# Projecting queries, keys and values for four batches at a time, and attention from spilled copies

## The chip, the cores and the metric

One core of a Trainium2 chip runs the whole program. The metric is the device time of one execution in microseconds. TensorE (PE) multiplies matrices, VectorE (DVE), ScalarE (ACT) and GpSimd (POOL) work element by element, and SyncE (SP) issues the transfers. Each engine takes its instructions strictly in the order in which they are written; engines wait for each other by semaphores.

## What is computed

The inputs are `x` and `ctx`, 8 batches of 128 rows and 512 columns, in float32. Two layers follow each other, each an attention-like block and a feed-forward block.

```python
# layer 0, x normalised first (p, g and t are 128x128 maps over the rows)
att = sum over a group of (Wp @ ln(x)) * (Wg @ ctx)
y   = groupnorm(Wz_grouped @ (att * (Wt @ ctx)))      # 8 groups of 16 rows
x1  = x + ctx + y
x2  = x1 + ln(x1) @ (weight_q * scales).T + bias
# layer 1, 16 query heads, 4 key/value heads, head size 96
hidden = concat([ctx, ln(x2)], axis=1)                # 256 tokens a batch
q = (ln(x2) @ Wq.T); k = hidden @ Wk.T; v = hidden @ Wv.T
out = softmax(q k / sqrt(96)) v                       # 128 x 256 scores a head
x3 = x2 + out @ Wo.T
result = x3 + fake_quant(fake_quant8(ln(x3)) @ fake_quant8(kernel) + bias)
```

## The kernel before, in words

**Splitting.** Products that need float32 accuracy are made from a rounded high part and a low remainder. `products` issues, for each pair of 128-row chunks, high by high, high by low and low by high: 3 matmuls in place of 1. So every projected tile is read out of PSUM twice: ScalarE copies it (high part), VectorE subtracts that copy from the tile (low part). GpSimd makes the low parts of the weights, 1024 columns in an instruction.

**Phase 1** (layer 0, all batches) has its own block. TensorE makes `p`, `g` and `z` for each batch, then group sums, transposes of the normalised rows, and `ffn` (12 matmuls of 512 columns a batch). Group statistics go round VectorE, TensorE (`group_sums`, `deviation_sums`) and GpSimd (`inverse_root`). The result `x2` goes to DRAM.

**Phase 2** (layer 1) is a second block. Its body is a hardware loop over batches, software-pipelined by hand: `heads(b, n)` does groups 2 and 3 of batch `b` and everything that follows the softmax, and fills the gaps on TensorE with the projections of batch `n = b + 1`; `project(n, b, f)` merges batch `b` with the output weights, finishes the projections of `n`, starts its scores for groups 0 and 1, and runs the feed-forward of `b`. A *group* is one key/value head with its 4 query heads: 4 heads x 3 matmuls of 256 columns for the scores (`head_scores`), 8 transposes of 128x128 (`prob_transpose`), 6 matmuls of 512 columns (`attend`), 9 of 512 columns (`merge`). There are 32 groups in all.

A batch's projections are: keys, 4 heads x 12 matmuls with 256 columns, weights of 96 columns standing (48 in all); queries, 3 x 12 matmuls of 512 columns, which come out with tokens on the partitions and so take 16 more transposes (`query_transpose`); values, 2 x 12 matmuls of 384 columns. Queries, keys and values stay in SBUF.

**Softmax.** VectorE takes the row maxima of four heads at once (`maxima`, 1024 columns), ScalarE does four exponentials with sums (`exps`), VectorE inverts the sums and multiplies each head's 256 columns by its own scalar, in four instructions (`scale_probs`, L1271). Two buffers hold the probabilities. Of each group's output, a fourth head is moved to other partitions by three small transfers (`move`), and `merge` needs them.

**Order.** Nothing is scheduled by a program: the order on each engine is the order of the calls in its function. SP has one queue; a wait on it holds up every transfer behind it.

## Time and profile before

| what | value |
|---|---|
| time of three executions | 482.56, 483.03, 484.94 us (median 483.03) |
| the profiled execution | span 481.1 us from first to last instruction; its time with what lies round the span was not taken |
| busy, share of the span | PE 425.8 us (89%), DVE 349.8 us (73%), ACT 211.8 us (44%), POOL 152.7 us (32%) |
| granted TensorE clock, mean | 0.950 of full speed |
| moved by DMA | 29.64 MB, mean 62 GB/s |

The shares are averages over stages that differ: 99 us of phase 1, 25 us until the loop runs, six turns of the loop, and the last two batches. A busy TensorE may still be slow: the line PEclk says at which clock.

### The profile page before, as it was taken

What the parts mean: (1) busy time and instruction counts of PE and PEld (TensorE: products, weight loads), DVE (VectorE), ACT (ScalarE), POOL (GpSimd) and SP (SyncE); (2) the same over time, 40 slices, a digit from 0 to 9 for tenths busy, and PEclk for the clock granted to TensorE, in tenths of its full rate; (3) what the DMA queues carried; (4) which work ended last, traced back from release to release, by engine and by line L of the source; (5) the groups of instructions that cost most, each with busy time, mean ns of one, the idle gap of its engine ahead of it and who ended that gap; (6) DMA issues with size and microseconds to landing.
All of it is one profiled execution on the core that took longest, in us unless ns stands there. A gap on an engine that the chain in (4) does not pass through costs nothing.

```text
span 481.1 us, 7430 instructions
## 1 busy us (share of the span) xinstructions
PE 425.8 (89%) x2395; PEld 353.8 (74%) x2402; DVE 349.8 (73%) x702; ACT 211.8 (44%) x559; POOL 152.7 (32%) x135
## 2 busy tenths in 40 slices
PE   2971777779999999999999999999999999999952
PEld 1431555578988988898888888888988898798740
DVE  6889799946854994499459746963895499557667
ACT  1436155154751564167326632662465156555300
POOL 3956819729201170126003400520160117000010
PEclk9995777989999999999999999999999999999995
DMA  8869201030020003000300030012002100210101
GB/s 276 290 242 429 123 22 66 22 110 2 0 81 19 2 3 102 15 0 8 108 4 0 11 109 0 0 29 91 0 0 82 38 0 1 69 31 0 27 8 44
DMA packets 22848, 29.64 MB, mean 62 GB/s; under 512 B 3248, under 2 KB 14128, under 8 KB 22576
## 3 DMA queue, kind: packets, MB, share of 16 engines
q1 hardware_dynamic: 22832, 29.45, 18.3%
q8 instruction: 8, 0.13, 0.1%
q14 instruction: 8, 0.07, 0.0%
HBM read 22.09 MB, written 4.19 MB: 55 GB/s over the span
## 4 chain that ended last, share of the span: by engine, by line
PE 50%; DVE 21%; issue 3%; ACT 3%; POOL 1%; DVEq 0%; POOLq 0%; ACTq 0%
PE psum L122 10%; PE psum L124 10%; PE psum L123 10%; PE psum L1501 5%; DVE probs L1271 4%; PE psum L1524 4%; PE psum L1522 4%; PE psum L1523 4%; ACT probs L1125 2%; DVE small L874 2%; DVE neg_max L1261 2%; PE psum L1477 2%; DVE q_t L1248 1%; DVE val L1248 1%; DVE p_t L1248 1%
## 5 line engine op out<-in xcount | busy, mean ns | idle before, releaser
L1031 POOL TENSOR_SCALAR var_eps<-mv 128x1 f32<-128x1 f32 x15 | 3.3, 223 | 199.7 <-DVE mv L1328 100.2
L1125 ACT ACTIVATE probs<-psum,neg_max 128x256 f32<-128x256 f32 x128 | 58.8, 484 | 14.0 <-DVE neg_max L1261 14.0
L1248 DVE TENSOR_TENSOR p_t<-psum,p_t 128x512 fp32r<-128x512 f32 x64 | 41.0, 681 | 28.8 <-ACT p_t L1135 28.8
L122 PE MATMUL psum<-w_hi,hid 128*128 128x512 f32 (+1 forms) x160 | 59.2, 370 | 0.0
L124 PE MATMUL psum<-w_hi,hid 128*128 128x512 f32 (+1 forms) x160 | 59.1, 370 | 0.0
L123 PE MATMUL psum<-w_lo,hid 128*128 128x512 f32 (+1 forms) x160 | 58.9, 368 | 0.0
L1135 ACT CAST p_t<-psum 128x512 fp32r<-128x512 f32 x64 | 34.4, 590 | 46.4 <-PE psum L124 36.8
L1271 DVE TENSOR_SCALAR probs<-probs,rinv 128x256 f32<-128x256 f32 x128 | 49.3, 446 | 1.1
L122 PE MATMUL psum<-hid,w_hi 128*96 128x256 f32 x128 | 37.7, 294 | 4.2 <-PEq L264 4.2
L1261 DVE TENSOR_REDUCE neg_max<-psum 128x4 f32<-128x1024 f32 x32 | 38.9, 1214 | 1.2 <-PE psum L124 0.8
L1172 ACT ACTIVATE probs<-psum 128x512 f32<-128x512 f32 x24 | 14.4, 598 | 57.6 <-PE psum L124 57.6
L122 PE MATMUL psum<-k_t,q_t 96*128 96x256 f32 x128 | 38.8, 303 | 0.7
L1522 PE MATMUL psum<-w_hi,o_t 128*128 128x512 f32 x96 | 38.1, 396 | 0.0
L1524 PE MATMUL psum<-w_hi,o_t 128*128 128x512 f32 x96 | 37.5, 390 | 0.0
L1523 PE MATMUL psum<-w_lo,o_t 128*128 128x512 f32 x96 | 37.5, 390 | 0.0
L1501 PE MATMUL psum<-ident,probs 128*128 128x128 f32 x256 | 34.4, 275 | 2.6 <-DVE p_t L1248 2.6
L123 PE MATMUL psum<-hid,w_hi 128*96 128x256 f32 x128 | 36.6, 286 | 0.0
L124 PE MATMUL psum<-hid,w_lo 128*96 128x256 f32 x128 | 36.5, 285 | 0.0
L123 PE MATMUL psum<-k_t,q_t 96*128 96x256 f32 x128 | 36.2, 283 | 0.0
L124 PE MATMUL psum<-k_t,q_t 96*128 96x256 f32 x128 | 36.1, 282 | 0.0
L122 PEld LDWEIGHTS psum<-w_hi,hid 128*128 128x128 f32 x160 | 30.1, 188 | 4.7 <-DVE q_t L1248 0.2
L1501 PEld LDWEIGHTS psum<-ident,probs 128*128 128x128 f32 x256 | 28.9, 140 | 6.1 <-DVE p_t L1248 3.9
(179 smaller groups left out, 1071.9 us busy)
## 6 DMA issues: line engine op xcount, KB each, us to landing
w_raw<-in_weights SPq DMA_DIRECT2D x9, 512.0 KB, 9.0
w_raw<-in_weights SPq DMA_DIRECT2D x1, 3072.0 KB, 15.8
o_t<-o_move SPq DMA_DIRECT2D x96, 32.0 KB, 1.9
xs<-in_x SPq DMA_DIRECT2D x8, 256.0 KB, 5.2
cs<-in_ctx SPq DMA_DIRECT2D x8, 256.0 KB, 5.1
ctx_raw<-in_ctx_t SPq DMA_DIRECT2D x8, 256.0 KB, 3.0
x_scratch<-xs SPq DMA_DIRECT2D x8, 256.0 KB, 2.0
x_next<-x_scratch SPq DMA_DIRECT2D x8, 256.0 KB, 2.6
```

Source lines behind the costliest of these rows:

```text
L122: nc.tensor.matmul(out, lh, rh, start=(i == 0), stop=False)
L123: nc.tensor.matmul(out, lh, rl, start=False, stop=False)
L124: last = nc.tensor.matmul(out, ll, rh, start=False, stop=(i == n - 1))
L1125: ins = nc.scalar.activation(probs[:, g % 2, h * S:(h + 1) * S], scores(g)[:, h, :], ACT.Exp, bias=neg_max[:, g % 2, h:h + 1], accum_out=r ...
L1135: nc.scalar.copy(p_t[:, HI, c, :], psum[:, PT_BANK[c], :]).then_inc(pt_hi, 1)
L1248: nc.vector.tensor_tensor(dst, src, high.bitcast(F32), ALU.subtract).then_inc(sem_out, 1)
L1261: nc.vector.tensor_reduce(neg_max[:, g % 2, :], scores(g), AX.X, ALU.max, negate=True)\
L1271: ins = nc.vector.tensor_scalar(at, at, rinv[:, g % 2, h:h + 1], None, ALU.mult)
L1501: ins = nc.tensor.transpose(psum[:, PT_BANK[c], h * P:(h + 1) * P], probs[:, g % 2, at:at + P], ident[:])
L1522: nc.tensor.matmul(psum[:, bank, :], oh, wh, start=first, stop=False)
L1523: nc.tensor.matmul(psum[:, bank, :], oh, wl, start=False, stop=False)
L1524: ins = nc.tensor.matmul(psum[:, bank, :], ol, wh, start=False, stop=last)
```

## The change

Both phases become one block without hardware loops. What it does:

- **Projections in units.** Four batches (a *quad*) are projected together: one *unit* is 12 matmuls of 512 columns with the four batches' tokens as the moving columns (`K`: 3 units for the context half and 3 for the latent half of a quad, `Q`: 12), or a `V` unit of one batch half (12 of 384 columns). There are 52 units: 14 for the context of both quads, then 19 and 19 for the latent halves. Weights are standing, so that queries and keys come out with head dimensions on the partitions; the 128 `query_transpose` calls' matmuls go, and 384 key matmuls of 256 columns become 144 of 512.
- **Context units run inside phase 1**, between its transposes and `ffn`. Three PSUM banks and four SBUF slots (`SLOTS`) carry them: ScalarE high part, VectorE low part, then `spill` on SP writes the slot to DRAM, and ScalarE may not refill a slot before its spill has landed (`slot_out`).
- **Attention** is unrolled over 32 groups `j`. Queries, keys and values of a batch are reloaded from DRAM (`load_qk`, `load_v`) into one of two buffers. `head_scores(j + 2)` is issued two groups ahead; there are three buffers of probabilities.
- **Scaling**: one `tensor_tensor` over 1024 columns per group, with the four inverse sums broadcast, takes the place of the four `tensor_scalar`.
- **Feed-forward of batch b - 2** is spread over the four groups of batch b on VectorE; `dense_transpose` and `dense` sit behind groups 2 and 3 on TensorE.
- All weight splitting of phase 1 is on GpSimd (before, two pieces were on VectorE).

```diff
+QUAD = 4
+QUADS = B // QUAD
+TOK = QUAD * P
+HEADS = B * KV
...
+PROJ_BANK = (5, 6, 7)
...
+SLOTS = 4
...
+CTX_UNITS = [[(kind, q, CTX, n) for kind, count in (("K", 3), ("V", QUAD)) for n in range(count)]
+             for q in range(QUADS)]
+LAT_UNITS = [[(kind, q, LAT, n) for kind, count in (("Q", 12), ("K", 3), ("V", QUAD)) for n in range(count)]
+             for q in range(QUADS)]
+PROJ = CTX_UNITS[0] + CTX_UNITS[1] + LAT_UNITS[0] + LAT_UNITS[1]
...
+                def spill(first, last):
+
+                    for u in range(first, last):
+                        kind, q, half, n = PROJ[u]
+                        slot, b = u % SLOTS, q * QUAD
+                        sp.wait_ge(proj_lo, u + 1)
...
+                        for rows, dims, head in ((slice(0, HD), slice(0, HD), c),
+                                                 (slice(HD, P), slice(32 * c, 32 * c + 32), 3)):
+                            where = q_dram[b:b + QUAD, dims, g, head] if kind == "Q" else \
+                                k_dram[b:b + QUAD, dims, head, half]
+                            sp.dma_start(where.rearrange("b d p t -> d b (p t)"),
+                                         stage[slot][rows].rearrange("r b p t -> r b (p t)").bitcast(F32))\
+                                .then_inc(slot_out[slot], 16)
...
+                sp.wait_ge(x2_stored, 16 * B)
+                sp.wait_ge(lat_done, B)
+                sp.wait_ge(z_mm, B)
+                sp.wait_ge(sum_done, B)
+                sp.dma_start(o_raw[:], w_o).then_inc(o_in, 16)
+                spills_landed(LAT_END[0])
+                load_qk(0)
+                spill(LAT_END[0] + 2, LAT_END[1] - 4)
+                load_v(0)
+                spill(LAT_END[1] - 4, LAT_END[1])
+                load_qk(1)
+                load_v(1)
...
+                def scale_probs(j):
+                    v.wait_ge(inv_done, j + 1)
+                    nc.vector.tensor_tensor(probs[j % 3][:], probs[j % 3][:],
+                                            rinv[j % 2][:].unsqueeze(2).to_broadcast([P, G, 2 * P]), ALU.mult)\
+                        .then_inc(scaled, 1)
...
-                def scale_probs(b, g):
-
-                    v.wait_ge(exp_done, upto(b, KV, g + 1))
-                    nc.vector.reciprocal(rinv[:, g % 2, :], rsum[:, g % 2, :]).then_inc(inv_done, 1)
-                    v.wait_ge(inv_done, upto(b, KV, g + 1))
-                    for h in range(G):
-                        at = probs[:, g % 2, h * S:(h + 1) * S]
-                        ins = nc.vector.tensor_scalar(at, at, rinv[:, g % 2, h:h + 1], None, ALU.mult)
-                    ins.then_inc(scaled, 1)
...
+                for j in range(HEADS):
+                    b, g = divmod(j, KV)
+                    if g == 0 and b >= 2:
+                        residual(b - 2)
+                    if j + 1 < HEADS:
+                        inverse_sums(j + 1)
+                        scale_probs(j + 1)
+                    if g == 0 and b >= 3:
+                        dense_scaled(b - 3)
+                    if j + 2 < HEADS:
+                        maxima(j + 2)
+                    pt_low(j)
+                    if b >= 2:
+                        if g == 0:
+                            dense_statistics(b - 2)
+                        if g == 1:
+                            dense_normal(b - 2)
+                        if g == 2:
+                            quantise_in(b - 2)
+                    if g == 1 and b >= 3:
+                        scale_out(b - 3)
+                    if j >= 1:
...
+                def project(first, last):
+
+                    for u in range(first, last):
+                        kind, q, half, n = PROJ[u]
+                        if u >= 3:
+                            pe.wait_ge(proj_lo, u - 2)
+                        if u == 0:
+                            pe.wait_ge(kv_split[LO], KV_UNITS)
+                        if half == CTX:
+                            pe.wait_ge(ctx_split[LO], 2 * q + 2)
+                        else:
+                            pe.wait_ge(tr_lo, turned("l", q * QUAD + QUAD - 1) + 1)
+                        if kind == "Q" and n == 0 and q == 0:
+                            pe.wait_ge(q_split[LO], Q_UNITS)
+                        tokens = (hid_hi[q], hid_lo[q])
+                        if kind == "V":
+                            pairs = [([h[:, k, n * P:(n + 1) * P] for h in tokens],
+                                      [w[:, k * 2 * HKV + HKV:(k + 1) * 2 * HKV] for w in (kv_hi, kv_lo)])
+                                     for k in range(KC)]
+                            products(nc, bank(PROJ_BANK[u % 3], HKV), pairs).then_inc(proj_mm, 1)
+                            continue
+                        weights, cols = ((q_hi, q_lo), HQ) if kind == "Q" else ((kv_hi, kv_lo), 2 * HKV)
+                        pairs = [([w[:, k * cols + n * P:k * cols + (n + 1) * P] for w in weights],
+                                  [h[:, k, :] for h in tokens]) for k in range(KC)]
+                        products(nc, bank(PROJ_BANK[u % 3]), pairs).then_inc(proj_mm, 1)
...
-                def heads(b, n):
-                    head_scores(b, 2)
-                    prob_transpose(b, 0)
-                    head_scores(b, 3)
-                    if n is None:
-                        pe.wait_ge(kt_lo, upto(b, 2, 1))
-                        merge(b - 1, 0)
-                    prob_transpose(b, 1)
-                    attend(b, 0)
-                    if n is not None:
-                        keys(n, 0)
-                    else:
-                        merge(b - 1, 1)
-                    prob_transpose(b, 2)
-                    attend(b, 1)
-                    if n is not None:
-                        queries(n, 0, b)
-                    else:
-                        merge(b - 1, 2)
-                    prob_transpose(b, 3)
-                    attend(b, 2)
-                    if n is not None:
-                        queries(n, 1, b)
-                        query_transpose(n, 0, b)
-                    else:
-                        merge(b - 1, 3)
-                    attend(b, 3)
-
-                def dense_transpose(b, bank=WO_BANK):
+                def dense_transpose(b, j):
...
-                def project(n, b, f, merging=True):
-                    if merging:
-                        pe.wait_ge(kt_lo, upto(n, 2, 1))
-                        pe.wait_ge(wo_lo, O_UNITS)
-                        merge(b, 0)
-                        merge(b, 1)
-                    query_transpose(n, 1, b)
-                    if merging:
-                        merge(b, 2)
-                        merge(b, 3)
-                    queries(n, 2, b)
-                    values(n, 0)
-                    query_transpose(n, 2, b)
-                    query_transpose(n, 3, b)
-                    head_scores(n, 0)
-                    if merging:
-                        dense_transpose(b)
-                    head_scores(n, 1)
-                    if merging:
-                        dense(b)
-                    keys(n, 1)
-                    values(n, 1)
-                    if f is not None:
-                        lat_transpose(f, b)
...
-                with pe.Fori(0, B - 2) as b:
-                    heads(b, b + 1)
-                    project(b + 1, b, b + 2)
...
+                for j in range(HEADS):
+                    b, g = divmod(j, KV)
+                    if j + 2 < HEADS:
+                        head_scores(j + 2)
+                    prob_transpose(j)
+                    if b >= 1:
+                        merge(b - 1, g)
+                    if j >= 1:
+                        attend(j - 1)
+                    if g == 2 and b >= 2:
+                        dense_transpose(b - 2, j)
+                    if g == 3 and b >= 2:
+                        dense(b - 2, j)
+                attend(HEADS - 1)
```

**TensorE, in the middle of a batch's groups.** Before, in the loop: the transposes of a group's probabilities, `attend` (`p_t`, `val`), then the next batch's queries (`w_hi`, `hid`).

```order
L1501 MATMUL psum<-ident,probs 128x128 x3
L1496 REGISTER_ALU
L1501 MATMUL psum<-ident,probs 128x128 [waits pt_lo]
L1501 MATMUL psum<-ident,probs 128x128 x3
L122 MATMUL psum<-p_t,val 96x512 [waits o_lo,pt_lo]
L123 MATMUL psum<-p_t,val 96x512
L124 MATMUL psum<-p_t,val 96x512
L122 MATMUL psum<-p_t,val 96x512
L123 MATMUL psum<-p_t,val 96x512
L124 MATMUL psum<-p_t,val 96x512
L122 MATMUL psum<-w_hi,hid 128x512 [waits exp_done]
L123 MATMUL psum<-w_lo,hid 128x512
```

After, in the second group of a batch: transposes, then at once `merge` (`o_w_hi`, `o_t`), then `attend`.

```order
L1313 MATMUL psum<-ident,probs_105 128x128 [waits pt_lo]
L1313 MATMUL psum<-ident,probs_105 128x128 x3
L1340 MATMUL psum<-o_w_hi,o_t_116 128x512 [waits moved10]
L1341 MATMUL psum<-o_w_lo,o_t_116 128x512
L1342 MATMUL psum<-o_w_hi,o_t_116 128x512
L1340 MATMUL psum<-o_w_hi,o_t_116 128x512 [waits moved11]
L1341 MATMUL psum<-o_w_lo,o_t_116 128x512
L1342 MATMUL psum<-o_w_hi,o_t_116 128x512
L1340 MATMUL psum<-o_w_hi,o_t_116 128x512 [waits moved12]
L1341 MATMUL psum<-o_w_lo,o_t_116 128x512
L1342 MATMUL psum<-o_w_hi,o_t_116 128x512
L75 MATMUL psum<-p_t_106,val_101 96x512 [waits o_lo,v_in0,pt_lo]
```

The projection's matmuls have gone from between the groups; the merge stands there.

**VectorE, in attention.** Before (`neg_max` is `maxima`, `p_t` the low part, `o_t` and `o_move` the output's low part):

```order
L1261 TENSOR_REDUCE neg_max<-psum 128x4 [waits s_mm]
L1267 RECIPROCAL rinv<-rsum 128x4 [waits exp_done]
L1271 TENSOR_SCALAR probs<-probs,rinv 128x256 [waits inv_done]
L1271 TENSOR_SCALAR probs<-probs,rinv 128x256 x3
L1248 TENSOR_TENSOR p_t<-psum,p_t 128x512 [waits pt_hi] x2
L1281 TENSOR_TENSOR o_t<-psum,o_t 96x384 [waits o_hi]
L1248 TENSOR_TENSOR o_move<-psum,o_move 96x128
```

After, one whole group, here the third of a batch, with the quantisation of `work` (`quantise_in`) ahead of the output's low part:

```order
L936 RECIPROCAL small_all<-small_all 128x4 [waits exp_done]
L940 TENSOR_TENSOR probs_104<-probs_104,small_all 128x1024 [waits inv_done]
L931 TENSOR_REDUCE small_all<-psum 128x4 [waits s_mm]
L947 TENSOR_TENSOR p_t_106<-psum,p_t_106 128x512 [waits pt_hi] x2
L976 TENSOR_SCALAR work<-work,small_all 128x512 [waits f_step]
L978 TENSOR_SCALAR work<-work 128x512 [waits f_step]
L982 TENSOR_SCALAR xq<-work 128x512 [waits xqt_mm,f_step]
L954 TENSOR_TENSOR o_t_115<-psum,o_t_115 96x512 [waits o_hi]
```

The scaling is one instruction, and `xq` is made behind the low parts of the probabilities.

**GpSimd, in the opening.** Before, the second half of phase 1 (`w_lo` is a weight's low part; `biases` adds `ffn_bias_sb`):

```order
L262 TENSOR_TENSOR w_lo<-w_raw,w_hi 128x1024 [waits unit_hi]
L318 TENSOR_SCALAR var_eps<-mv 128x2 [waits ln1_mv]
L320 TENSOR_TENSOR rstd<-var_eps,minus_half 128x2 [waits pool_step]
L318 TENSOR_SCALAR var_eps<-mv 128x2 [waits ln1_mv]
L320 TENSOR_TENSOR rstd<-var_eps,minus_half 128x2 [waits pool_step]
L341 TENSOR_TENSOR xs<-xs,ffn_bias_sb 128x512 [waits ln1_done] x4
L366 TENSOR_TENSOR hid<-ctx_raw,hid 128x4x128 [waits ctx_hi]
L262 TENSOR_TENSOR w_lo<-w_raw,w_hi 128x1024 [waits unit_hi] x2
L372 TENSOR_SCALAR var_eps<-mv 128x1 [waits lat_step]
L375 TENSOR_TENSOR rstd<-var_eps,minus_half 128x1 [waits lat_eps]
L262 TENSOR_TENSOR w_lo<-w_raw,w_hi 128x1024 [waits unit_hi] x3
```

After, from the first root of the latent rows to the biases of the second quad:

```order
L392 TENSOR_SCALAR small_all<-mv 128x2 [waits lat_mv]
L394 TENSOR_TENSOR small_all<-small_all 128x2 [waits pool_step]
L423 TENSOR_TENSOR q_lo<-q_raw,q_hi 128x1024 [waits q_high]
L392 TENSOR_SCALAR small_all<-mv 128x2 [waits lat_mv]
L394 TENSOR_TENSOR small_all<-small_all 128x2 [waits pool_step]
L423 TENSOR_TENSOR q_lo<-q_raw,q_hi 128x1024 [waits q_high] x2
L392 TENSOR_SCALAR small_all<-mv 128x2 [waits ln1_mv]
L394 TENSOR_TENSOR small_all<-small_all 128x2 [waits pool_step]
L423 TENSOR_TENSOR q_lo<-q_raw,q_hi 128x1024 [waits q_high]
L392 TENSOR_SCALAR small_all<-mv 128x2 [waits ln1_mv]
L394 TENSOR_TENSOR small_all<-small_all 128x2 [waits pool_step]
L423 TENSOR_TENSOR q_lo<-q_raw,q_hi 128x1024 [waits q_high] x2
```

The six low parts of the query weights (`q_lo`) now stand between four inverse roots that wait for VectorE's statistics (`lat_mv`, `ln1_mv`), and the first query unit on TensorE waits for all six (`q_split`).

## Rows read from the trace of the kernel before

**Rows 1.** The profile's page: TensorE's busy time, and its granted clock in 40 slices.

```profile
PE 425.8 (89%) x2395; PEld 353.8 (74%) x2402; DVE 349.8 (73%) x702; ACT 211.8 (44%) x559; POOL 152.7 (32%) x135
PEclk9995777989999999999999999999999999999995
```

**Rows 2.** Windows: start:end, us; busy time and instructions by engine, clock, DMA share, GB/s.

```profile
0.00:34.00 34.00, 24.38 (x54) 10.64 (x54) 25.30 (x60) 9.20 (x15) 21.60 (x28) 1.00 0.82 280
34.00:99.00 65.00, 38.44 (x145) 29.27 (x146) 59.74 (x87) 26.66 (x46) 42.02 (x32) 0.76 0.34 135
219.00:265.00 46.00, 45.31 (x276) 39.34 (x278) 32.67 (x70) 21.72 (x64) 11.85 (x11) 1.00 0.11 31
450.00:481.00 31.00, 15.92 (x69) 10.54 (x68) 21.10 (x47) 3.42 (x8) 2.80 (x5) 0.78 0.08 26
```

**Rows 3.** TensorE's timeline in the loop: start, duration (us), instruction.

```profile
260.46 0.38 PE L122 MATMUL psum<-k_t,q_t 96*128 96x256 f32 x1
...
261.99 1.04 PE L1501 MATMUL psum<-ident,probs 128*128 128x128 f32 x8
...
267.34 0.28 PE L122 MATMUL psum<-hid,w_hi 128*96 128x256 f32 x1
...
270.15 1.03 PE L1501 MATMUL psum<-ident,probs 128*128 128x128 f32 x8
270.95 0.48 PE L122 MATMUL psum<-p_t,val 128*96 128x512 f32 x1
...
272.42 0.39 PE L122 MATMUL psum<-w_hi,hid 128*128 128x512 f32 x1
...
275.15 1.03 PE L1501 MATMUL psum<-ident,probs 128*128 128x128 f32 x8
```

**Rows 4.** TensorE's timeline in phase 1, round a wait.

```profile
63.56 0.79 PE L803 MATMUL psum<-ffn_hi,ln_t 128*128 128x512 f32 x1 [4.30 <-DVE ln_t L543]
...
67.99 0.43 PE L804 MATMUL psum<-ffn_lo,ln_t 128*128 128x512 f32 x1
```

**Rows 5.** VectorE's timeline: loop, and at 94 us the 1024-column subtraction.

```profile
94.27 1.21 DVE L262 TENSOR_TENSOR w_lo<-w_raw,w_hi 128x1024 fp32r<-128x1024 f32 x1
...
256.30 2.04 DVE L1271 TENSOR_SCALAR probs<-probs,rinv 128x256 f32<-128x256 f32 x4
...
265.93 1.21 DVE L1261 TENSOR_REDUCE neg_max<-psum 128x4 f32<-128x1024 f32 x1
...
268.46 1.28 DVE L1248 TENSOR_TENSOR p_t<-psum,p_t 128x512 fp32r<-128x512 f32 x2
...
271.21 1.14 DVE L1271 TENSOR_SCALAR probs<-probs,rinv 128x256 f32<-128x256 f32 x4
...
290.94 0.69 DVE L1324 TENSOR_TENSOR x_cur<-psum,x_cur 128x512 f32<-128x512 f32 x1 [2.91 <-PE psum L1524]
...
296.64 0.43 DVE L1343 TENSOR_SCALAR xq<-work 128x512 bf16<-128x512 f32 x1
...
302.07 2.03 DVE L1271 TENSOR_SCALAR probs<-probs,rinv 128x256 f32<-128x256 f32 x4
```

**Rows 6.** GpSimd's timeline: phase 1, then the loop.

```profile
47.75 2.35 POOL L262 TENSOR_TENSOR w_lo<-w_raw,w_hi 128x1024 fp32r<-128x1024 f32 x1
...
52.85 4.99 POOL L341 TENSOR_TENSOR xs<-xs,ffn_bias_sb 128x512 f32<-128x512 f32 x4
...
63.33 0.71 POOL L320 TENSOR_TENSOR rstd<-var_eps,minus_half 128x2 f32<-128x2 f32 x1
...
256.11 1.28 POOL L1053 TENSOR_TENSOR work<-work,bias_q 128x512 f32<-128x512 f32 x1 [8.14 <-DVE work L1349]
...
262.57 2.00 POOL L1058 TENSOR_SCALAR work<-work,small 128x512 f32<-128x512 f32 x1
...
269.09 1.30 POOL L1067 TENSOR_TENSOR x_cur<-work,x_cur 128x512 f32<-128x512 f32 x1
```

**Rows 7.** DMA issues: count, KB each, median us to landing.

```profile
ctx_raw<-in_ctx_t SPq DMA_DIRECT2D x8, 256.0 KB, 3.0
```

More of the change, by code:

```diff
@@ L390, in _ @@
[L390 to L402 removed]
+                ln_root(3, ln0_mv, ln0_rstd)
@@ L414, in dense_high, with context_high @@
-                def dense_high(first, last):
-                    for k in range(first, last):
+                        act.wait_ge(arrived[u], 16)
+                        nc.scalar.copy(chunk(dst, u), chunk(raw, u)).then_inc(split[HI], 1)
+                def context_high(i):
+                    act.wait_ge(ctx_in[i], 16)
+                    for half in range(2):
+                        at = slice(2 * half, 2 * half + 2)
+                        nc.scalar.copy(hid_hi[i][:, at], hid_raw[i][:, at]).then_inc(ctx_split[HI], 1)
@@ L755, in p_and_g @@
[L755 to L763 removed]
+                            pe.wait_ge(wzt_out, 1)
+                        pe.wait_ge(pz_out, b + 3 if b < QUAD else b + 7)
```

1988 lines of the change are left out of this document (945 added, 1043 removed).

## The prediction

> **What bounds the kernel now.** I read the page first, for where TensorE works and at which clock: it is busy 89% of the span, and from the fourteenth slice on it has the full clock, while before that the clock dips to 5 to 7 tenths [rows 1]. The windows then say which limit holds where [rows 2]. In a turn of the loop TensorE is busy 45.31 of 46 us at full clock, VectorE 32.67: TensorE bounds the loop, and a turn takes 302.07 - 256.30 = 45.77 us [rows 5]. From 34 to 99 us TensorE is busy only 38.44 of 65 us, at 0.76 of the clock, and VectorE 59.74: there a chain of statistics through VectorE and GpSimd bounds. The last 31 us are again a chain (TensorE 15.92). So there are two things to win: columns on TensorE in the loop, and idle TensorE in phase 1.
>
> **Less work on TensorE.** Paces at full clock are start to start in the timeline [rows 3]: 12 score matmuls 261.99 - 260.46 = 1.53 us; 24 key matmuls 270.15 - 267.34 = 2.81; 8 transposes 0.80; `attend` 272.42 - 270.95 = 1.47; 12 matmuls of 512 columns 2.73. So 9 of 512 (`merge`) take 2.05, and 12 of 384 (values), by their columns, 2.05. Projections of a batch before: keys 5.62, queries 8.19, values 4.10, 16 transposes 1.60 = 19.5 us. After: 36 `K` and `Q` units x 2.73 + 16 `V` units x 2.05 = 131.1 us, 16.4 a batch. TensorE is relieved of 8 x 3.1 = 25 us; anything beyond that must come from filling its idle time.
>
> **The opening.** I walk its chain with GpSimd's prices [rows 6]: 1024 columns 2.35 us, 512 columns 4.99 / 4 = 1.25, a root 1.2 (estimate: its power takes 0.71, a short addition and a hand-over stand ahead of it). `p`, `g` and `z` end near 34 us as before. The first unit needs the context (the last of 5.4 MB at 280 GB/s [rows 2], some 19 us, plus issue and landing 3: near 22), two low halves of it and three of the weights, with a sum and a root between them: 5 x 2.35 + 1.25 + 1.3 = 14.3 us and the copies ahead, so 39.5. Three units run to 50. VectorE's `turned_low("x", 0)` stands behind `normalise(1)`, whose root stands behind four `dense_low`: 56.5, and `ffn(0)` waits for it. TensorE then works to 70.3. `deviation_sums(1)` stands behind `ffn(2)`; only then come the root and, behind it on GpSimd, the last context half, so unit 7 starts at 74.5. The second group norm on VectorE delays the latent rows 2 and 3 to 92; context units last until 101. The first query unit needs all six `q_lo`, and the last two of them stand behind a root that waits for `x1_statistics(3)` at 102: 102 + 1.2 + 2 x 2.35 = 108. GpSimd's own work up to there is 13 x 2.35 + 20 x 1.25 + 9 x 1.2 = 66 us; the rest of its 96 us since 12 us is waiting, and it is the least certain part.
>
> From 108 us TensorE has 24 `Q`, 6 `K` and 8 `V` units, four `ffn`, eight turns (0.4 each), the kernel's scales (2.2) and two groups of scores: 30 x 2.73 + 8 x 2.05 + 4 x 2.73 + 3.2 + 2.2 + 3.1 = 117.7 us. After a wait it restarts slowly: behind 4.30 us of idling ten matmuls took 67.99 - 63.56 = 4.43 us, twice their 2.28 [rows 4], so 2 us more. With 3 us for late latents and spills the last unit ends at **231 us**.
>
> **The spills.** Each is 512 KB. A 256 KB transfer in short rows landed in 3.0 us [rows 7], so 3.0 (both halves at once) to 6.0 us. A slot comes round every 4 x 2.73 = 10.9 us, less 1.3 for the two copies: 9.6 us of cover. Without cover each unit costs a quarter of the excess. The output weights and the first reload (5.4 MB) are ahead of one spill: 19 us at 280 GB/s, where slots and banks cover 7 x 2.73 = 19. I take nothing beyond the 3 us above.
>
> **The scaling.** Nothing in the trace is a broadcast multiply. The nearest row is the 1024-column subtraction of two SBUF tiles, 1.21 us; the four separate scalings took 1.14 undisturbed and 2.04 and 2.03 beside GpSimd's addition [rows 5, 6]. Bounds are 1.14 and 2.04; I take 1.21. Alone this edit is worth +0.07 x 32 = 2 us of VectorE, hidden or not, and its gain can only be in the disturbed groups.
> The Trainium skill ("VectorE: DVE Perf Modes", "The perf-mode tier table") speaks against it: a two-tensor operation in float32 has no doubled rate, a scalar one has, and by its formula 1024 columns take 1.22 us. The trace agrees (1.21), so by the rule the sum stays as it is, with a small loss per undisturbed group.
>
> **Attention.** TensorE per group: 1.53 + 0.80 + 2.05 + 1.47 = 5.85 us; a batch 23.4, with the dense transposes and products 1.3 more, 24.7. VectorE per group: inverse 0.2, scaling 1.21, maxima 1.17, two low parts 1.2 [rows 5], output's low part 0.6: 4.4, so 17.6 a batch. The feed-forward took from 290.94 to 296.64 + 0.43 = 297.07, of which 1.1 was waiting for the root: 5.0; with `dense_scaled` 0.7 and `scale_out` 1.3 it is 7.0. Together 24.6: the two engines tie. But VectorE's share is uneven: groups 0 and 1 have 6.7 and 7.4 us. It can trail, for the next transposes want its results some 3 us later, but `xq` ends 5.2 us into group 2, behind a lag of 2.8, at 8.0, and TensorE's `dense_transpose` wants it at 5.85. Nothing else fills the 2.2 us: **27 us a batch**. Behind `dense_transpose` in the order stand the next scores, so all of the next group slips with it.
> Batch 0 has no merge, but its third group waits for `load_qk(1)`, issued after the last unit (2.3 MB, 9 us): 18. Batch 1: 23.5; batch 2: 25.5; five at 27; 2 less for the end without scores: **200 us**.
>
> **The tail.** Before, the last group's end to the last instruction took some 28 us of the window from 450 [rows 2]. After, `dense_scaled(6)` waits for `quantise_out(5)` on GpSimd, and `residual(7)` stands behind it on VectorE; the same again for batch 7. A `quantise_out` took 269.09 + 1.30 - 262.57 = 7.8 us [rows 6]. It adds 6: **34 us**.
>
> Sum: 231 + 200 + 34 = 465 us against the span of 481.1, so 16 us less. The median lies 1.9 us above that span; 483.0 - 16 = **467 us**. A measurement tells about 0.5% (2.4 us) from no change.
>
> **The rivals.**
> *TensorE stays fed.* If GpSimd waits 12 us and not 30, the first query unit starts at 90 and the units end at 213; if `xq` is in time, a batch takes 24.9 and attention 190; tail 31: 434, so 436. For it: the orders are interleaved closely, and each of my waits is small. Against: `q_lo` behind two roots, `xq` so late in its group. Chance 0.25.
> *VectorE sets the pace, slower than before.* GpSimd and VectorE get in each other's way: 2.04 against 1.14 us beside an addition [rows 5, 6]. GpSimd is busy 10 us a batch. If all it overlaps takes 1.8 times, scaling, normalising and quantising grow by some 5 us and the lag carries over: 31 us a batch, and 8 us more in the opening, whose work is now all on GpSimd: 467 + 5 x 4 + 8 = 495 at the most; it decides from 29.1 us a batch on, 467 + 5 x 2.1 + 8 = 485.5. Against: beside GpSimd's scalar operation the loss was small. Chance 0.2.
> The Trainium skill ("GPSIMD Engine Reference", "Specifications") has the rule: the engines share SBUF interfaces, with contention when VectorE has two SBUF inputs or a doubled rate; the broadcast multiply is of the first kind, the four old ones of the second, so the edit doesn't leave it.
> *Spills are late.* Landing in 11.5 us, the cycle of four slots gives (11.5 - 9.6) / 4 = 0.5 us a unit, 38 units: 18 us, 485; no change to speak of. Against: half the bandwidth is free. Chance 0.1.
> My forecast: 0.45, by itself 452 to 480.
>
> **How the numbers follow.** The range takes in the fed case and the weaker part of the slow one: 436 to 489. Faster: 0.44 of the forecast's 0.45, all 0.25 and a little of the spills: 0.71. Same: 0.07. Slower: 0.22.
>
> **What would show it.** Units end near 231, with idle TensorE at 34 to 40, 70 to 75, 88 to 91 and 101 to 108 and half clock behind them; transposes of `xq` waiting 2 us for VectorE; a scaling of 1.2 us; batches 27 us apart; 34 us behind the last group. It is wrong if ScalarE waits for DMA at its copies, or if VectorE idles more than 3 us a batch while TensorE does not wait.

## The result

The changed kernel took **510.8 us** (median of 4 runs, 508.1 to 513.3) against 482.8 (482.5 to 484.9) for the kernel before on the same chip: ratio 1.058, 95% interval 1.053 to 1.062. It is slower by 28 us. The prediction was 467 (436 to 489), so it was wrong in sign, and 44 us off. The profiled execution has a span of 511.5 us.

The page of the changed kernel, lines as in [rows 1], then its DMA traffic:

```profile
PE 413.0 (81%) x2027; PEld 332.0 (65%) x2034; DVE 330.4 (65%) x556; ACT 193.4 (38%) x487; POOL 137.7 (27%) x128
PEclk9989798885999998969985999998899999898895
DMA packets 42750, 78.32 MB, mean 153 GB/s; under 512 B 4833, under 2 KB 30049, under 8 KB 40673
```

TensorE is busy 13 us less than in [rows 1], and it is idle for 98 us of the span, where it was 55. (It was to save 25 us of work; the lower clock, 0.913 in the mean against 0.950, hides the rest. The best kernel below, at 0.969, is busy 395.0 us, 31 less.) The other engines have less to do too. So the loss is in waits, and in the half clock behind them. Which waits, the table of TensorE's waits says (line, what it waited for: us in all, times, longest):

```profile
PE psum L1351 <- DVE xq L982: 22.0, 8, 7.6
PE psum L1219 <- DVE t L757: 12.9, 3, 7.4
PE psum L75 <- issue: 10.2, 2, 9.7
PE psum L1176 <- DVE t L757: 7.9, 1, 7.9
PE psum L75 <- DVE stage L862: 7.6, 1, 7.6
PE psum L75 <- POOL q_lo L423: 7.2, 1, 7.2
PE psum L1313 <- DVE yout L988: 6.7, 5, 1.3
PE psum L75 <- POOL hid_lo L429: 4.1, 1, 4.1
PE psum L1270 <- DVE k_max L871: 2.3, 1, 2.3
```

Three of these have their like in the kernel before, where TensorE waits 8.7 and 6.9 us for `t` and 6.2 for `xq` in the tail: the wait for `t` at L1176, the first one at L1219 (5.3), and the 7.6 us for `xq` in the tail. The other large ones are places in the new order. The 9.7 us for `issue`, which names no releaser, end at 272.7, just as the last part of `load_qk(1)` has landed (272.6). The windows (columns as in [rows 2]) show the stages:

```profile
0.00:34.00 34.00, 21.31 (x45) 8.83 (x46) 21.87 (x54) 11.04 (x17) 17.26 (x21) 0.99 0.93 332
34.00:99.00 65.00, 49.64 (x206) 38.95 (x204) 44.22 (x73) 25.31 (x41) 41.94 (x34) 0.89 0.34 109
200.00:220.00 20.00, 17.73 (x73) 13.59 (x71) 3.36 (x5) 5.65 (x13) 2.39 (x1) 0.98 0.99 288
220.00:240.00 20.00, 14.63 (x52) 11.79 (x53) 9.76 (x10) 8.61 (x12) 13.77 (x5) 0.74 0.80 247
365.00:393.00 28.00, 24.42 (x149) 20.16 (x149) 23.23 (x41) 14.74 (x45) 6.25 (x7) 1.00 0.45 124
480.00:511.00 31.00, 13.52 (x59) 8.85 (x58) 19.96 (x44) 1.75 (x3) 11.17 (x14) 0.79 0.15 49
```

From 34 to 99 us TensorE does 11 us more than before [rows 2]: that part of the idea works. A batch of attention, 365 to 393, has 24.4 us of TensorE in 28. The DMA engines are full from 200 to 220, and from 220 to 240 the clock is 0.74 in the mean.

Set against the prediction's own landmarks (us; the last column is `all_groups_23`, the best kernel of the experiments, 457.9 us):

| | predicted | changed kernel | all changes, groups 2 and 3 |
|---|---|---|---|
| first Q unit starts | 108 | 120.3 | 103.6 |
| from there to the end of the last unit | 123 | 135.9 | 122.3 |
| attention, up to the start of the last `attend` | 200 | 224.7 | 198.1 |
| from there to the end | 34 | 30.7 | 30.6 |
| sum (span) | 465 | 511.5 | 454.6 |

The four differences, 12.3 + 12.9 + 24.7 - 3.3, are the 46.5 us between the predicted span and the measured one. The first three each got experiments.

### The profile page after: what moved, and what is told of

It is laid out like the page before. It is cut to its first block, busy times and chain, and to the rows that moved or that the text cites. A ratio compares the mean times of both kernels' runs of the same rounds, so it can differ in the third digit from the quotient of the medians.

```text
span 511.5 us, 6013 instructions
## 1 busy us (share of the span) xinstructions
PE 413.0 (81%) x2027; PEld 332.0 (65%) x2034; DVE 330.4 (65%) x556; ACT 193.4 (38%) x487; POOL 137.7 (27%) x128
## 4 chain that ended last, share of the span: by engine, by line
PE 40%; DVE 32%; DMA 8%; ACT 7%; issue 5%; POOL 4%; SPq 2%; ACTq 0%; DVEq 0%
PE psum L75 8%; PE psum L77 8%; PE psum L76 8%; DVE probs L940 5%; DMA q_scratch<-stage 4%; DVE small_all L931 4%; DVE p_t L947 3%; PE psum L1313 3%; ACT probs L618 2%; DVE o_t L954 2%; DMA q_t<-q_scratch 2%; ACT o_t L634 2%; DVE small_all L909 2%; DVE t L757 2%; DVE xs L826 2%
## 5 line engine op out<-in xcount | busy, mean ns | idle before, releaser
L618 ACT ACTIVATE probs<-psum,small_all 128x256 f32<-128x256 f32 x128 | 59.1, 478 | 29.7 <-DVE small_all L931 29.7
L627 ACT CAST p_t<-psum 128x512 fp32r<-128x512 f32 x64 | 35.3, 590 | 56.5 <-PE psum L1313 56.5
L75 PE MATMUL psum<-hid_hi,q_hi 128*128 128x512 f32 x96 | 41.6, 433 | 14.8 <-DVE stage L862 7.6
L954 DVE TENSOR_TENSOR o_t<-psum,o_t 96x512 fp32r<-96x512 f32 x32 | 21.8, 682 | 37.5 <-ACT o_t L634 37.5
L931 DVE TENSOR_REDUCE small_all<-psum 128x4 f32<-128x1024 f32 x32 | 39.0, 1218 | 9.2 <-PE psum L77 9.0
L1340 PE MATMUL psum<-o_w_hi,o_t 128*128 128x512 f32 x96 | 42.0, 437 | 0.3 <-DVE x2c L960 0.3
L76 PE MATMUL psum<-hid_lo,q_hi 128*128 128x512 f32 x96 | 40.0, 417 | 0.0
L940 DVE TENSOR_TENSOR probs<-probs,small_all 128x1024 f32<-128x1024 f32 x32 | 39.2, 1225 | 1.1
L77 PE MATMUL psum<-hid_hi,q_lo 128*128 128x512 f32 x96 | 39.9, 415 | 0.0
L1342 PE MATMUL psum<-o_w_hi,o_t 128*128 128x512 f32 x96 | 38.5, 401 | 0.0
L1341 PE MATMUL psum<-o_w_lo,o_t 128*128 128x512 f32 x96 | 38.4, 400 | 0.0
L75 PEld LDWEIGHTS psum<-k_t,q_t 96*128 96x128 f32 x128 | 25.5, 199 | 12.8 <-issue 11.0
```

What stands on the lines that cost most here:

```text
L75: nc.tensor.matmul(out, lh, rh, start=(i == 0), stop=False)
L76: nc.tensor.matmul(out, lh, rl, start=False, stop=False)
L77: last = nc.tensor.matmul(out, ll, rh, start=False, stop=(i == n - 1))
L618: ins = nc.scalar.activation(probs[j % 3][:, h, :], scores(j)[:, h, :], ACT.Exp, bias=neg_max[j % 2][:, h:h + 1], accum_out=rsum[j % 2][:, ...
L627: nc.scalar.copy(p_t[j % 2][:, HI, c, :], bank(PT_BANK[c])).then_inc(pt_hi, 1)
L931: nc.vector.tensor_reduce(neg_max[j % 2][:], scores(j), AX.X, ALU.max, negate=True)\
```

## The experiments

The theory: the loss is the order of the queues in three stretches, and each stretch's share comes back when its order is mended. The rivals: VectorE (its scaling, or its sharing with GpSimd) or the DMA traffic itself is the limit, and then waits only move. Each run was timed beside the kernel before, on one chip, but not all on the same one; medians of this kernel before were 481.8 to 482.6. The changed kernel itself was timed once, so a gain against its 510.8 us is a difference between chips, and one or two us of it mean little.

### The scaling, alone

`four_scalings` is the changed kernel with

```
-  nc.vector.tensor_tensor(probs[j % 3][:], probs[j % 3][:], rinv[j % 2][:].unsqueeze(2).to_broadcast(...), ALU.mult)
+  for h in range(G):
+      at = probs[j % 3][:, h, :]
+      ins = nc.vector.tensor_scalar(at, at, rinv[j % 2][:, h:h + 1], None, ALU.mult)
```

> The changed kernel with the one broadcast multiplication per group taken back to four multiplications by a column, as before. Theory (VectorE is idle some 8 us a batch in this loop and its scaling isn't what TensorE waits for; GpSimd works little there): within 2 us of 510.8, with VectorE's scaling 1.15 us where GpSimd is still and up to 2 us where it works. Rival (the broadcast multiplication is what keeps the loop at 28 us or better): slower by over 3 us, by up to 32 x 0.8 = 26.

512.2 us (508.5 to 513.1) against 510.8: no difference that the runs can tell. `before_broadcast` makes the opposite edit in the kernel before:

> The kernel before with the broadcast multiplication alone. VectorE's scaling falls from 49.3 us in all to 39. Theory (the kernel before isn't paced by that scaling): 480 to 484.5, no change that can be measured. Rival (part of the saving lies on the path, as the 2.0 us scalings stand ahead of a transposition that TensorE waits for): 473 to 479.

478.3 us (477.6 to 480.2), ratio 0.992, 0.990 to 0.994. The theory failed here and the rival's range held: a small true gain of 4 us. The groups of VectorE's lines (busy, mean ns), first the changed kernel, then the kernel before with the broadcast, then the changed kernel with four:

```profile
L940 DVE TENSOR_TENSOR probs<-probs,small_all 128x1024 f32<-128x1024 f32 x32 | 39.2, 1225 | 1.1
```

```profile
L1270 DVE TENSOR_TENSOR probs<-probs,rinv 128x1024 f32<-128x1024 f32 x32 | 47.3, 1479 | 1.1
```

```profile
L942 DVE TENSOR_SCALAR probs<-probs,small_all 128x256 f32<-128x256 f32 x128 | 40.2, 377 | 1.1
```

So the operation costs 1.23 us undisturbed. In the kernel before, where GpSimd works beside it, it averages 1.48 us against 1.54 for four (49.3 us in 32 groups), and a turn of the loop goes from 45.77 [rows 5] to 45.11 us (298.73 - 253.62, starts of two such scalings). In the changed kernel GpSimd is mostly still at those times, and the two forms cost nearly the same, 1.23 and 40.2 / 32 = 1.26 us. Beside GpSimd the broadcast isn't spared: in the kernel before the slowest took 2.18 us. Why a saving of 0.06 us a group on VectorE gives 0.66 us a turn stays open: in the trace a wait of TensorE of 0.40 us a turn for `p_t` (L1501) is gone and one of 0.26 us for `k_t` is new, which is 0.14 of it. The scaling isn't part of the loss.

### The output weights

`o_early` takes the 3 MB load out from behind unit 34 and spreads it:

```
+  for u in range(O_UNITS):
+      sp.dma_start(chunk(o_raw, u), chunk(w_o, u)).then_inc(o_in[u], 16)
+      spill(27 + u, 28 + u)
...
-  sp.dma_start(o_raw[:], w_o).then_inc(o_in, 16)
```

> The changed kernel with its output weights loaded in six parts of 0.5 MB, one behind each of the spills of units 27 to 32, instead of 3 MB at once behind unit 34. Theory (one bulk load and the reload of batch 0, 4.9 MB ahead of one spill in the same queue, kept the staging slots full and stopped TensorE for 7.65 us at 225.4, with a low clock behind it): that wait and ScalarE's 4.24 and 9.43 us behind it go, the last unit ends 9 to 13 us earlier, and the time is 498 to 502. Rival (the units of the second four are late for another cause, their own split on VectorE and ScalarE): the wait of 7.65 us goes, but less than 3 us comes back.

505.5 us (504.0 to 508.3): 5 back, not 9 to 13. TensorE's wait for `stage` was gone, but its wait for `k_max` had grown. In the changed kernel, then in this one:

```profile
197.35 1.11 PE L1270 MATMUL psum<-ident,k_max 128*128 128x128 f32 x4 [2.29 <-DVE k_max L871]
225.37 0.79 PE L75 MATMUL psum<-hid_hi,q_hi 128*128 128x512 f32 x1 [7.65 <-DVE stage L862]
```

```profile
202.48 1.11 PE L1273 MATMUL psum<-ident,k_max 128*128 128x128 f32 x4 [6.31 <-DVE k_max L874]
```

The dense weights (1 MB) now stood in the queue behind the last part. `o_kmax` asks for them two units later:

```
-  project(LAT_END[0], LAT_END[0] + 3)
+  project(LAT_END[0], LAT_END[0] + 5)
   kernel_maxima_rows()
```

and likewise on VectorE and ScalarE.

> As the kernel with the output weights in six parts, and the dense layer's maxima, their transposition, spread and rounding each two units later. Theory (the six parts brought 5 us and not 9 to 13, since the dense weights' load then came behind one of them and TensorE stood 6.3 us for k_max): that wait is under 1 us, and the time is 497 to 501. Rival (the parts cost bandwidth that the spills need, wherever they stand): 503 to 506, with a new wait for stage or for the reload of batch 0.

498.4 us (496.8 to 501.8). The wait is 1.6 us, the first Q unit to the last takes 123.05 us in place of 135.9, and 12.4 us are back: nearly all of the second row of the table.

### The reload of batch 1

`load1_early` issues it when the last reader of its space, the last Q unit, is done:

```
-  spill(LAT_END[0] + 2, LAT_END[1] - 4)
+  spill(LAT_END[0] + 2, LAT_END[1] - 7)
+  load_qk(1)                      # waits for proj_mm LAT_END[1] - 7, before LAT_END[1]
```

with `load_v(0)` and `load_v(1)` two and four units on.

> The changed kernel with the reloads of batch 1 issued when the last Q unit is done, between the spills of the last seven units, in place of behind the last unit. Theory (TensorE's 9.7 us wait for the scores of batch 1 at 272.7 is the 2.4 MB reload that is issued at 257.6 behind everything): the wait falls under 2 us, the half clock behind it goes, batches 0 and 1 take 42 to 45 us in place of 53, and the time is 499 to 503. Rival (the reloads delay the last spills, which then stop TensorE in the last units as the output weights did): a wait of 5 us or more for stage in the last seven units and 507 to 511.

506.2 us (504.1 to 507.8): 4.6 back, three short of the theory's range. The 9.7 us wait is gone and no wait for `stage` came in the last seven units, so the rival falls; batches 0 and 1 take 47.3 us in place of 52.9, not 42 to 45. TensorE's waits there are now these:

```profile
260.90 1.07 PE L1315 MATMUL psum<-ident,probs 128*128 128x128 f32 x8 [2.12 <-issue]
...
268.59 1.17 PE L1315 MATMUL psum<-ident,probs 128*128 128x128 f32 x8 [0.59 <-DVE p_t L949]
271.14 0.44 PE L75 MATMUL psum<-p_t,val 128*96 128x512 f32 x1 [1.38 <-DVE o_t L956]
276.76 0.44 PE L75 MATMUL psum<-p_t,val 128*96 128x512 f32 x1 [1.38 <-DVE o_t L956]
```

In batch 0 there is no merge to cover the hand-overs from ScalarE to VectorE; that this is what makes the batch long is argued from these rows, no run tests it.

### The opening

`opening_order` changes GpSimd's order (the context's low part and `q_lo` ahead of roots that wait for VectorE) and lets ScalarE split all query weights before `y_normal(1)`.

> The changed kernel with only the opening's orders changed: ScalarE splits all query weights before it waits for the second group statistics, and GpSimd takes the context's low part, two of the query weights' low parts and the root of batches 2, 3 ahead of what waits for VectorE. Theory (the three waits of TensorE between 77 and 120 us, 4.1 for hid_lo, 7.4 for t and 7.2 for q_lo, come of work queued behind roots on GpSimd): the first Q unit starts at 104 to 110 in place of 120.3 and the time is 496 to 502. Rival (GpSimd and VectorE take their time from each other, so earlier low parts only stretch VectorE's normalisations from 1 to 3 us or more): first Q unit at 116 or later, time over 506.

501.6 us (499.9 to 502.3): the time is in the theory's range, the first Q unit, at 113.6, lies between the two. TensorE's wait for the latent rows 2 and 3 had grown from 7.4 to 10.5 us, because `second_sum(3)` stood on VectorE behind a split that waited for ScalarE's `y_normal(1)`. `opening_two` adds

```
+  second_sum(3, 4)
+  x2_statistics(1)
   group_affine(1)
   projected(7, 8)
-  second_sum(3, 4)
   turned_low("l", 0, 1)
-  x2_statistics(1)
+  normalise(1, lat_rstd, lat_done)
```

moves `y_normal(1)` two units on, and lets GpSimd wait for `lat_done` before the bulk of `q_lo`.

> As the kernel with the opening's new order, and further: batch 3's second sum, its statistics and its normalisation stand ahead of the second group's affine and of the splits that wait for ScalarE, ScalarE's normal of the second four comes two units later, and GpSimd splits the query weights only when VectorE has normalised batches 2 and 3. Theory (the 10.5 us wait for t at 101.7 is VectorE's and ScalarE's order behind the second group's statistics): turns of latent rows 2 and 3 at 89 to 93, first Q unit at 102 to 106, time 488 to 495. Rival (the second four's chain, pushed back, comes late for unit 15 instead): first Q unit as said, but a new wait for t of 5 us or more by 125 us, and 496 to 502.

491.5 us (490.3 to 493.0): 19 us back in all, 17.1 of them at the first Q unit, which starts at 103.2. The rival's wait didn't come. `opening_ungated` takes only that last wait out again:

```
-  pool.wait_ge(lat_done, QUAD)
   low(q_split, q_raw, q_hi, q_lo, 1, 5)
```

> As the kernel with the opening's second order, but GpSimd doesn't wait for VectorE's normalisation of batches 2 and 3 before it splits the query weights. Theory (VectorE's normalisation out of and into SBUF shares something with GpSimd's work and loses all of it while GpSimd runs): the normalisation at 87.6 takes 3 to 5 us in place of 1.00 for its pair, the turns of latent rows 2 and 3 come 2 to 4 us later, and the time is within 3 us of 491.5, since the query weights are then ready earlier. Rival (the slow normalisations of the opening have another cause, such as the DMA traffic): it stays at 1.0 us, and the first Q unit starts 2 us earlier.

495.7 us (493.5 to 497.3): 4 us slower for a wait less, a little beyond the 3 that the theory allowed. But the first Q unit starts at 104.7, only 1.5 us later. Another 2.5 us of the 4.3 between the two profiled spans lie in batches 3 to 7 of the attention, whose code is the same: they take 145.6 us against 143.0 in `opening_two`, as the clock fell to half in one more of them. So 1.5 us is what the wait is shown to be worth. VectorE's and GpSimd's timelines (start, duration), with the wait:

```profile
87.60 1.00 DVE L754 TENSOR_SCALAR t<-xs,mv,small_all 128x512 f32<-128x512 f32 x2
...
89.71 4.71 DVE L823 TENSOR_TENSOR xs<-xs,t 128x512 f32<-128x512 f32 x2
...
88.67 10.33 POOL L423 TENSOR_TENSOR q_lo<-q_raw,q_hi 128x1024 fp32r<-128x1024 f32 x4 [1.86 <-DVE t L754]
```

and without:

```profile
86.97 0.68 DVE L843 TENSOR_TENSOR hid_lo<-psum,hid_hi 128x512 fp32r<-128x512 f32 x1
87.57 4.37 DVE L753 TENSOR_SCALAR t<-xs,mv,small_all 128x512 f32<-128x512 f32 x2
...
86.76 10.16 POOL L423 TENSOR_TENSOR q_lo<-q_raw,q_hi 128x1024 fp32r<-128x1024 f32 x4
```

The same two normalisations take 1.00 or 4.37 us, by whether GpSimd is at work; an operation with one input in PSUM, in the row above, keeps its 0.68; GpSimd's four take 2.5 to 2.6 each in the mean, against 2.35 [rows 6]. TensorE then stood 3.0 us at 93.3, for `hid_lo` behind it on VectorE. So the opening's 12 us come back by order, with sharing as a second, smaller price that the order decides.
The Trainium skill ("SBUF — State Buffer", "SBUF: two separate sides") calls the pair of ports an exclusive lock that the first to start holds for its whole instruction, for a VectorE operation in a doubled rate or with two SBUF inputs. The trace agrees: the two operations took 1.87 and 2.57 us where alone each took 0.54, and they ended 0.3 us behind the ends of GpSimd's first and second subtraction, so each lost most of what was left of the one that ran when it started, 1.3 and 2.0 us.

### The attention

`attn_order` changes VectorE's order alone:

```
   if g == 0 and b >= 3: dense_scaled(b - 3)        # was behind the scaling
   ...
   maxima(j + 2)
+  if g == 2 and b >= 2: quantise_in(b - 2)         # was behind pt_low
   pt_low(j)
```

and `scale_out(b - 3)` goes from group 1 into group 0.

> The changed kernel with VectorE's order alone changed in the attention: the dense layer's scaled output goes ahead of residual and scaling in a batch's first group, the scale of the output into that group's idle 1.7 us, and the quantised input ahead of the probabilities' low parts in the third group. Theory (the loop is paced by TensorE's own 24.7 us a batch plus two waits for VectorE's order, 2.18 and 1.33 us a batch): batches 3 to 6 take 25 to 26 us in place of 28.1, the half clock behind the 2.2 us waits goes too, and the time is 489 to 498. Rival (VectorE's own work paces the loop, so waits only move to other rows): 506 to 511, with new waits of TensorE for p_t or probs.

500.1 us (495.7 to 500.8): 10.7 back, above the theory's range. The wait for `yout` is gone; TensorE's other wait is 1.8 us, now for `p_t`, and batches take 26.2 and 27.8 us in turn, the longer ones with a stretch at half clock. VectorE works without a gap from group 0 to group 2, so I tried the maxima last in group 2:

```
-  maxima(j + 2)
   if g == 2 and b >= 2: quantise_in(b - 2)
   pt_low(j)
+  maxima(j + 2)
```

> As the kernel with VectorE's new order in the attention, and the maxima of a batch's third group behind its low parts. Theory (VectorE works without a gap from the first to the third group of a batch, and TensorE's last wait of 1.8 us there is for the low part behind 1.2 us of maxima): that wait falls under 0.7 us, batches 3 to 6 take 24.7 to 25.5 us, and the time is 491 to 497. Rival (the exponentials of the group after come late then, and TensorE waits for them or for the scaled probabilities): 499 to 504.

516.7 us (512.7 to 518.0), and the rival was right, by another engine than I had thought of. TensorE's rows of one batch:

```profile
385.15 0.38 PE L1354 MATMUL psum<-ident,xq 128*128 128x128 bf16 x4 [0.70 <-DVE p_t L947]
389.78 1.94 PE L1316 MATMUL psum<-ident,probs 128*128 128x128 f32 x8 [2.77 <-ACT xq_t L641]
```

Batches 3 to 6 took 30.7 us. The wait meant fell to 0.70, and one of 2.77 for ScalarE's copy of the turned `xq` came in: in ScalarE's order the copy stood behind the exponentials, which now waited for the late maxima. `attn_act` reorders ScalarE to match:

```
   pt_high(j)
+  if g == 2 and b >= 2:
+      out_high(j - 1)
+      quantised(b - 2)
   exps(j + 2)
```

> As the kernel with the third group's maxima last (516.7 us), and ScalarE's order to match: in that group the output's high part and the copy of the turned quantised input go ahead of the exponentials. Theory (the six waits of 2.8 us for xq_t there were ScalarE's queue: the copy stood behind exponentials that waited for the late maxima): those waits go, batches 3 to 6 take 24.7 to 25.8 us, time 490 to 497. Rival (VectorE's and ScalarE's work of the third group doesn't fit beside TensorE's 24.7 us in any order): batches of 26.2 us or more, 499 to 504.

499.6 us (498.9 to 501.6): the 2.8 us waits went, as the theory said, but batches take 26.9, as the rival said. Two waits were left, 1.0 before L1356 and one at the dense layer:

```profile
378.79 0.38 PE L1356 MATMUL psum<-ident,xq 128*128 128x128 bf16 x4 [0.96 <-DVE p_t L949]
386.25 1.02 PE L1367 MATMUL psum<-kernel_q,xq_t 128*128 128x512 bf16 x4 [1.24 <-issue]
```

The second is for the fourth group's `p_t`, behind that group's maxima. The last run does for group 3 what this one did for group 2.

### Everything together

> The changed kernel with all of it: output weights in six parts and the dense maxima two units later, batch 1 reloaded after the last Q unit, the opening's second order, and the attention's with ScalarE's to match. Theory (the waits found are the whole of the loss and lie in different stretches, so that their gains add: 14 opening, 12 output weights, 4.6 reload, 12 to 16 attention): 464 to 472, faster than the kernel before. Rival (what one edit frees another takes: spills against reloads, or the clock): 473 to 482.

464.0 us (462.7 to 466.0), ratio 0.962, 0.958 to 0.967. The single gains, 19.3 (opening_two), 12.4 (o_kmax), 4.6 (load1_early) and 11.2 (attn_act), sum to 47.5; 46.8 were measured. They add within the scatter of the runs, as the gains of separate stretches would.

`all_groups_23` is this kernel with `late = g >= 2 and b >= 2` on VectorE and ScalarE.

> As the kernel with all changes (464.0 us), and VectorE's maxima behind the low parts in the fourth group too, with ScalarE's output part ahead of its exponentials there. Theory (TensorE's second wait in a batch, 1.24 us before the dense layer, is for the low part that stands behind 1.2 us of maxima): the wait falls under 0.3, batches 3 to 6 take 25.5 to 26 us in place of 26.9, time 456 to 460. Rival (the exponentials, 2.4 us of ScalarE, then come too late for the next batch's first scaling): batches of 27 us or more, 464 to 470.

**457.9 us** (456.4 to 458.7), ratio 0.951, 0.950 to 0.953: faster than both kernels, as the theory said. Batches 3 to 6 take 25.5 us, and TensorE's wait before the dense layer is gone; the window of one (columns as before) has TensorE busy 24.85 of 26 at full clock and VectorE 23.96, the tie that the prediction spoke of:

```profile
349.00:375.00 26.00, 24.85 (x153) 20.82 (x153) 23.96 (x41) 14.98 (x49) 6.76 (x8) 1.00 0.61 160
```

## Why the prediction was wrong, step by step

In the prediction's own terms these steps failed. In the opening: "TensorE then works to 70.3" (it worked to 77.1), and VectorE's operations at their undisturbed prices. In the spills: "nothing beyond the 3 us" (12.9 more). In the attention: 18 us for batch 0 (some 24), and 27 us a batch (28.1, and 29.6 to 31.2 where the clock fell).

**What bounds, and what TensorE saves: right.** The bound was read correctly. From the first Q unit on, 117.7 us of work and 5 of waits were predicted, 123; with the queue cleared, 122.3 and 123.05 were measured.

**The opening, 108 predicted, 120.3 measured.** Up to `turned_low("x", 0)` the walk held: first unit 41.2 (39.5), turn 55.0 (56.5). Then unit 7 came at 81.2 (74.5), the latent rows at 102.3 (92) and the first Q unit at 120.3:

```profile
102.28 1.97 PE L1219 MATMUL psum<-ident,t 128*128 128x128 f32 x8 [7.38 <-DVE t L757]
...
120.26 0.76 PE L75 MATMUL psum<-hid_hi,q_hi 128*128 128x512 f32 x1 [7.17 <-POOL q_lo L423]
```

I had named all three waits, and each came later than I said: 12 us in all. The first 6.7 us, unit 7's, are TensorE's own. From 55.00 on it worked without a gap to the deviation sums, four `V` units, three `ffn` and four turns. That is 18.0 us at the prediction's own prices (4 x 2.05 + 3 x 2.73 + 4 x 0.4), and the first six of the 22 us ran at half clock (0.50 from 55 to 60). The walk had given this work 13.8 us. The sums came at 76.79 in place of some 70:

```profile
76.79 0.28 PE L1208 MATMUL psum<-small_all,group_ones 128*128 128x4 f32 x2
```

and from there to unit 7 it was 4.1 us (4.2 predicted). The other 5.6 us came between unit 7 and the first Q unit, where VectorE's operations were priced undisturbed. The pair at 99.67 took 3.0 us and the pair of first sums ahead of it 3.4, `q_lo` beside them:

```profile
96.31 3.43 DVE L826 TENSOR_TENSOR xs<-xs,t 128x512 f32<-128x512 f32 x2
99.67 3.01 DVE L757 TENSOR_SCALAR t<-xs,mv,small_all 128x512 f32<-128x512 f32 x2
```

The rival of contention put 8 us on the opening, where at most 5.6 of the 12.3 us can be its, and its 4 us a batch never came.

**The spills: the term that I took as nothing was 12.9 us.** Landing in quiet was as predicted (3.0 and 3.3 us for the two parts). The cover of 19 us was right as well: TensorE stopped at 225.37 - 7.65 = 217.72, 18.8 us after SyncE issued the load:

```profile
198.93 0.72 SPq L351 DMA_DIRECT2D o_raw<-in_w_o  x1
```

What was wrong is what had to pass in that time. I counted 5.4 MB; the spills of the units that ran meanwhile share the same DMA engines. From 197 to 226 us they moved

```profile
DMA packets 3000, 8.06 MB, mean 278 GB/s; under 512 B 198, under 2 KB 2679, under 8 KB 2679
```

and of this 7.55 MB, at 301 GB/s, in the 25.1 us from the issue of the load until the slot came free (ScalarE's row): two fifths more than the 5.4 MB, at a rate no worse than the 280 GB/s that I took.

```profile
224.00 0.60 ACT L587 ACTIVATE stage<-psum 128x512 fp32r<-128x512 f32 x1 [9.43 <-DMA q_scratch<-stage]
```

A tie of 19 against 19 isn't a zero: whatever was left out falls on TensorE in full, and behind the wait it ran at half clock until 231 us, some 3 us more (14 matmuls 0.43 us apart in place of 0.23). The shorter wait for `k_max` just before had half clock behind it too. My test for it, "ScalarE waits for DMA at its copies", was the right one.

**The scaling: right** (1.21 predicted, 1.23 measured in all 32; a slowed one, as 2.04 was, didn't occur in this kernel). For the kernel before I put this edit at 2 us more of VectorE, with a gain only in the groups beside GpSimd. VectorE's scaling fell by 2 us (49.3 to 47.3), and the kernel by 4.

**The attention, 200 predicted, 224.7 measured.** Batches 0 and 1 took 52.9 us and not 41.5. `load_qk(1)` was foreseen, but TensorE's wait is 9.70 us and not the part of it that 18 us allow, batch 0's hand-overs weren't priced (it takes some 24 us, not 18, even with the reload early), and the scores restart at half clock. With the reload early the two still take 47.3, so some 5.6 us are the reload's and 5.8 batch 0's. Batch 2: 24.85 (25.5). Batches 3 to 7 were 27 less 2 at the end; an undisturbed one is 28.12 (421.30 - 393.18, starts of two `residual`). The 2.2 us wait for `xq` is right to a tenth. The missing 1.1 is a wait of 1.3 us that I didn't see: the dense layer's output lies in the bank that the second half of the next transposes wants, and `dense_scaled` empties it only behind residual and scaling:

```profile
385.70 0.40 PE L1351 MATMUL psum<-ident,xq 128*128 128x128 bf16 x4 [2.18 <-DVE xq L982]
396.01 0.63 PE L1313 MATMUL psum<-ident,probs 128*128 128x128 f32 x4 [1.33 <-DVE yout L988]
```

Some 6 us more are in batches 3, 6 and 7 (31.17, 29.76, 29.55), where the clock fell behind the wait; and the 2 us less at the end didn't come, as the last of these waits is 3.1 us. In all batches 3 to 7 took 146.7 us in place of 133. The fall of the clock is best seen in batch 3, where the clock is the column before the last two:

```profile
350.00:354.00 4.00, 2.35 (x11) 1.40 (x9) 3.97 (x6) 2.20 (x9) 3.07 (x3) 1.00 0.45 138
354.00:358.00 4.00, 3.47 (x18) 3.47 (x19) 2.50 (x6) 0.78 (x2) 0.00 (x0) 0.54 0.30 108
358.00:362.00 4.00, 4.00 (x16) 3.47 (x15) 2.45 (x3) 3.01 (x10) 0.00 (x0) 0.60 1.04 258
```

**The tail: 30.7, predicted 34.** Less than thought; not studied.

**The rivals.** "TensorE stays fed" (436) was the wrong way. "VectorE sets the pace" had the right sign and not the mechanism: the loop's waits are order, since most of them go by reordering the same work. "Spills are late" named a steady lateness; it was one burst. The cases were priced one by one, with small waits named in each stretch, and no case had all of them a few microseconds larger at once. That is the case that came, and the range ended 22 us below it.

Open stays what keeps batch 0 at 24 us, and the 7.6 us wait for `xq` in the tail.

## What to carry to other kernels

Where a transfer's time ties with its cover, count what else moves in that time before calling it hidden: here 7.55 MB passed where 5.4 were counted, and it cost 12 us. When an order by hand is new, list for each buffer, PSUM banks too, who empties it and what stands ahead of that on its engine; here mending such places, the load's among them, gave 53 us and took no arithmetic out. Reordering one engine is half an edit: the engines that it feeds need the same order, as ScalarE's queue showed by turning a gain of 11 us into a loss of 6.

## What the runs showed of the hardware that I had not expected

- VectorE beside GpSimd: two float32 operations of 512 columns, SBUF to SBUF, took 1.00 us alone and 4.37 beside GpSimd's subtractions, which themselves went from 2.35 to some 2.55. Those with an input in PSUM kept 0.68.
- The clock: after idling 2.18 us in a batch of the changed kernel TensorE ran at 0.54 to 0.60 for some 7 us in batch 3 and at full clock in batches 4 and 5, after the same wait. That is two levels, 1.2 and 2.4 GHz, mixed in the window. After waits of 1.7 to 1.8 us (`attn_order`) the clock fell in three batches of five. With waits of 1.0 and 1.24 us (`attn_act`) batches 3 to 6 took 26.88 us each, without one such episode. What decides between two equal waits is not shown; it moves a batch by 1.6 us, and so a kernel's time by some us.
- Spills of 384 KB landed in 3.0 us in the median; the first three behind the two bulk loads took 20.6, 18.8 and 9.6. In the best kernel the DMA engines are full from 160 to 200 us, and TensorE's only wait there is 2.1 us for `k_max`, whose maxima on VectorE waited 2.3 us for the dense weights.
